# Cross keys and values of the even batches projected in the quantising stage of a decoder layer, with changes behind the attention

### What does this kernel compute?

```python
ln_out = _ln(hidden_states, ln_w, ln_b)
q  = _ln(fp8_linear(ln_out, wq))     # 8 groups x 2 heads x 128
k  = _ln(fp8_linear(ln_out, wk)); v = fp8_linear(ln_out, wv)
core = _gqa(q, k, v)
qx = _ln(fp8_linear(ln_out, wqx))
kvx = einsum('bsi,oi->bso', cond, w_kv_x)      # cond is ctx_2048, float32
kx, vx = split(kvx, 2); kx = _ln(kx per group)
xout = _gqa(qx, kx, vx)
cat = concatenate([core, xout])
return einsum(fp8(cat), wproj) * scales
# third sublayer: residual + silu(h @ W_in.T + mod * (h @ A) @ B) * up @ W_down.T
# mod = 0.1 * tanh(causal attention @ A)
```

### Which lines change?

The quantising stage gets a new class `ContextKeys`. It loads the key and value weights of the cross attention and the contexts of the even batches, splits both, projects 16 combinations of a pair of groups and an even batch in two halves of 128 tokens (32 events of 12 matmuls), and stores them. Its events are spread over the items of the stage. `attend` skips the projection of keys and values for these units and reads loaded tiles instead; it has two buffers instead of three for the projected inputs, and three instead of five for its output. The transposes of the quantising stage use 6 instead of 8 banks, its output 3 smaller buffers. Behind the attention: four instead of two buffers for the residual rows of the projection; the first batch of the modulation is loaded and normalised in the projection stage; the block that cleared `b_raw` alone is gone, and the clearing stands in the modulation; `ln` is loaded there, too; the splitting of `b_raw` is cut in two parts and placed behind the first weights; the last group of rows of the MLP is done in two halves.

Parts of the diff:

```diff
-        self.NX, self.NKV, self.xs_d, self.A = 3, 3, xs_d, A
+        self.NX, self.NKV, self.xs_d, self.A = 3, 2, xs_d, A
...
+class ContextKeys:
+    UNITS = [(half, b, i) for half in range(2) for b in range(0, NB, 2) for i in range(2)]
+    EVENTS = 2 * len(UNITS)
...
+    def load_weights(self, sp, pair):
+        wait(sp, self.ready, pair - 1)
+        cut = HPG * HD2
+        for k in range(KB):
+            sp.dma_start(self.raw[pair % 2][:, k, :, :],
+                         self.A["w_cross"][GP * pair:GP * pair + GP, k * P:(k + 1) * P, cut:cut + 2 * HD2].rearrange("g p c -> p g c")
+                         ).then_inc(self.raw_in[pair % 2], 16)
+    def load_context(self, sp, v):
+        wait(sp, self.c_lo_ready, v)
+        b = 2 * (v % (NB // 2))
+        sp.dma_start(self.craw[:, :, :], self.A["ctxT"].rearrange("(k p) n -> p k n", p=P)[:, :, b * SEQ:(b + 1) * SEQ]
+                     ).then_inc(self.c_in, 16)
+    def store(self, sp, e):
+        (half, b, i), j = self.UNITS[e // 2], e % 2
+        sp.wait_ge(self.evacuated[j], e // 2 + 1)
+        sp.dma_start(self.kvx_d[2 * half + i, b // 2, :, j, :], self.out[e % 3][:, :]).then_inc(self.stored[e % 3], 16)
...
+    def sum_rows(self, dve, pair):
+        dve.wait_ge(self.raw_in[pair % 2], 16 * KB * (pair // 2 + 1))
+        self.nc.vector.tensor_reduce(self.sums[:, pair % 2, :], self.raw[pair % 2][:, :, :, 0:HD2].rearrange("p k g c -> p (k g) c"),
+                                     axis=AX.X, op=ALU.add).then_inc(self.summed, 1)
+        dve.wait_ge(self.summed, pair + 1)
+        self.nc.vector.tensor_scalar(self.means[:, pair % 2, :], self.sums[:, pair % 2, :], 1.0 / HD2, None, ALU.mult
+                                     ).then_inc(self.meaned, 1)
+    def centre(self, pool, pair):
+        pool.wait_ge(self.meaned, pair + 1)
+        keys = self.raw[pair % 2][:, :, :, 0:HD2].rearrange("p k g c -> p (k g) c")
+        self.nc.gpsimd.tensor_tensor(keys, keys, self.means[:, pair % 2, :].unsqueeze(2).to_broadcast([P, KB * GP, HD2]),
+                                     ALU.subtract).then_inc(self.centred, 1)
...
+    def high(self, act, pair):
+        act.wait_ge(self.centred, pair + 1)
+        if pair >= 2:
+            act.wait_ge(self.done, self.EVENTS // 2 - 2 * (3 - pair))
+        for src, hi, lo in self.parts(pair):
+            last = self.nc.scalar.copy(hi, src)
+        last.then_inc(self.hi_ready, 1)
+    def low(self, dve, pair):
+        dve.wait_ge(self.hi_ready, pair + 1)
+        for src, hi, lo in self.parts(pair):
+            last = self.nc.vector.tensor_tensor(lo, src, f32(hi), ALU.subtract)
+        last.then_inc(self.ready, 1)
+    def high_context(self, act, v):
+        act.wait_ge(self.c_in, 16 * v + 16)
+        wait(act, self.done, 4 * (v - 1))
+        self.nc.scalar.copy(self.c_hi[v % 2][:, :, :], self.craw[:, :, :]).then_inc(self.c_hi_ready, 1)
+    def low_context(self, pool, v):
+        pool.wait_ge(self.c_hi_ready, v + 1)
+        self.nc.gpsimd.tensor_tensor(self.c_lo[v % 2][:, :, :], self.craw[:, :, :], f32(self.c_hi[v % 2][:, :, :]), ALU.subtract
+                                     ).then_inc(self.c_lo_ready, 1)
+    def project(self, pe, e):
+        (half, b, i), j, v = self.UNITS[e // 2], e % 2, e // 4
+        pe.wait_ge(self.ready, 2 * half + i + 1)
+        pe.wait_ge(self.c_lo_ready, v + 1)
+        wait(pe, self.evacuated[j], e // 2)
+        tok = slice(j * P, (j + 1) * P)
+        for k in range(KB):
+            for y, (c, w) in enumerate(((self.c_hi, self.hi), (self.c_hi, self.lo), (self.c_lo, self.hi))):
+                last = self.nc.tensor.matmul(self.ps[j][:, :], c[v % 2][:, k, tok], w[:, i, k, :],
+                                             start=(k == 0 and y == 0), stop=(k == KB - 1 and y == 2))
+        last.then_inc(self.done, 1)
+    def evacuate_wait(self, eng, e):
+        eng.wait_ge(self.done, e + 1)
+        wait(eng, self.stored[e % 3], 16 * (e // 3))
+    def evacuate_by_act(self, act, e):
+        self.evacuate_wait(act, e)
+        self.nc.scalar.copy(self.out[e % 3][:, :], self.ps[e % 2][:, :]).then_inc(self.evacuated[e % 2], 1)
+    def evacuate_by_dve(self, dve, e):
+        self.evacuate_wait(dve, e)
+        self.nc.vector.tensor_copy(self.out[e % 3][:, :], self.ps[e % 2][:, :]).then_inc(self.evacuated[e % 2], 1)
...
+        def events(q):
+            return [e for e in range(X.EVENTS) if 32 + 5 * e + (10 if 2 * e >= X.EVENTS else 0) in range(8 * q, 8 * q + 8)]
+        def by_dve(e):
+            return e % 4 == 3
+        LAST = max(q for q in range(40) if events(q))
+        WEIGHTS_IN, SUMS, HIGHS = {6: 2, 7: 3}, {1: 0, 2: 1, 10: 2, 11: 3}, {2: 0, 3: 1, 13: 2, 14: 3}
+        TRANSPOSES = {4: 1, 13: 2, 20: 3}
+        LOWS = {3: 0, 4: 1, 13: 2, 14: 3}
+        CONTEXTS_IN, CONTEXTS = {0: 1, 3: 2, 5: 3, 9: 4, 11: 5, 14: 6, 16: 7}, {2: 0, 4: 1, 7: 2, 9: 3, 13: 4, 15: 5, 18: 6, 20: 7}
...
+            X.centre(pool, 0)
+            X.centre(pool, 1)
+            X.low_context(pool, 0)
+            R.inverse_deviation(pool, 1)
+            R.normalise_by_pool(pool, 1, range(J))
+            X.low_context(pool, 1)
+            X.low_context(pool, 2)
+            R.inverse_deviation(pool, 2)
+            R.normalise_by_pool(pool, 2, range(J // 2))
+            X.low_context(pool, 3)
+            R.normalise_by_pool(pool, 2, range(J // 2, J))
+            X.centre(pool, 2)
+            X.centre(pool, 3)
+            X.low_context(pool, 4)
+            R.inverse_deviation(pool, 3)
+            R.normalise_by_pool(pool, 3, range(J // 2))
+            X.low_context(pool, 5)
+            R.normalise_by_pool(pool, 3, range(J // 2, J))
+            X.low_context(pool, 6)
+            X.low_context(pool, 7)
...
+            for e in range(X.EVENTS):
+                if e in TRANSPOSES:
+                    transpose_rows(TRANSPOSES[e], range(KB))
+                X.project(pe, e)
...
-            for q in range(total + AHEAD):
+            for q in range(LAST + 1):
                 if q < total:
                     n, i, h = ITEMS[q]
                     scale(q)
-                if q >= AHEAD:
+                if q in HIGHS:
+                    X.high(act, HIGHS[q])
+                if q in CONTEXTS:
+                    X.high_context(act, CONTEXTS[q])
+                if AHEAD <= q < total + AHEAD:
                     magnitude(q - AHEAD)
+                for e in events(q):
+                    if not by_dve(e):
+                        X.evacuate_by_act(act, e)
...
-    NX, NKV, NV, NCAT = U.NX, U.NKV, 3, 5
+    NX, NKV, NV, NCAT = U.NX, U.NKV, 3, 3
...
+        kvr, kvr_in = [m.sb(f"kvr{i}", [P, J, 2 * KC]) for i in range(2)], [m.sem(f"kvr_in{i}") for i in range(2)]
...
+        def projected(d):
+            return d >= SELF and d % 2 == 0
+        def slot(d):
+            return (d - SELF) // 2
+        def units_here(d):
+            return d if d <= SELF else SELF + (d - SELF) // 2
+        def keys_values(d, j):
+            return kvr[slot(d) % 2][:, j, :] if projected(d) else pkv_ps[:, :]
+        def wait_keys(eng, d, j):
+            if projected(d):
+                eng.wait_ge(kvr_in[slot(d) % 2], 16 * (slot(d) // 2) + 16)
+            else:
+                eng.wait_ge(kv_done, J * units_here(d) + j + 1)
...
+                if projected(d):
+                    if slot(d) >= 2:
+                        sp.wait_ge(k_normed, J * (d - 4) + J)
+                        sp.wait_ge(v_ready, J * (d - 4) + J)
+                    sp.dma_start(kvr[slot(d) % 2][:, :, :], kvx_d[pair, b // 2]).then_inc(kvr_in[slot(d) % 2], 16)
+                    return
...
-                if not exists(d):
+                if not exists(d) or projected(d):
...
-                                        pkv_ps[:, 0:KC].rearrange("p (s c) -> p s c", c=HD2),
+                                        keys_values(d, j)[:, 0:KC].rearrange("p (s c) -> p s c", c=HD2),
...
-        x, y = [raw[:, i, :] for i in range(2)], [raw[:, 2 + i, :] for i in range(2)]
+        x, y = [raw[:, i, :] for i in range(NR)], [m.sb(f"y{i}", [P, D])[:, :] for i in range(2)]
...
+            for i in range(2):
+                sp.wait_ge(y_out[i], 16)
+            M.load(sp, 0)
...
+            M.squares(dve, 0)
             for p in TAIL:
                 post(p)
+                if p == TILES - 2:
+                    M.normalise(dve, 0)
...
-        with nc.Block() as block:
-            @block.gpsimd
-            def _(pool):
-                nc.gpsimd.memset(b_raw[:, :], 0.0).then_inc(b_zero, 1)
-                pool.wait_ge(b_zero, 1)
...
+        raw = [W.raw[:, 2 * i:2 * i + 2, :].rearrange("p s (k c) -> p (s k) c", c=FC) for i in range(2)]
+        raw.append(m.sb("raw2", [P, KB, FC])[:, :, :])
         b_raw = m.sb("b_raw", [MROWS, FF])
+        ln = m.sb("ln", [P, 2, KB])
...
+                sp.dma_start(ln[:, :, :], A["ln4"]).then_inc(ln_in, 16)
+                sp.wait_ge(b_zero, 1)
...
```

(77 more changed lines are left out.)

363 lines of the change are left out of this document (215 added, 148 removed).

### Where does the old version spend its time?

How to read it: one execution, slowest core, us unless ns; L and a number is a source line. 1 busy time by engine, 2 the same in 40 slices (tenths; PEclk the granted TensorE clock), 3 DMA queues, 4 the chain that set the end, 5 groups by cost and what they waited for, 6 DMA issues and landing times. The chain is left out here.

```text
span 2743.0 us, 45235 instructions
## 1 busy us (share of the span) xinstructions
PE 2465.9 (90%) x15656; PEld 2093.0 (76%) x15672; DVE 1886.9 (69%) x3144; ACT 1555.3 (57%) x3854; POOL 1098.6 (40%) x1104
## 2 busy tenths in 40 slices
PE   6788712999999999999999979986999799999998
PEld 4566512898898988888888768865999688888886
DVE  5999876888888887777766679775998712121222
ACT  3999865777777776676766644223777512121211
POOL 2233152666666665555655500442443211111111
PEclk7999855999999999999999989997999899999999
DMA  4211238445455544343333134334321222222112
GB/s 166 111 49 47 90 97 265 155 155 175 154 162 156 176 144 145 108 137 108 100 107 95 60 106 150 103 104 142 100 78 38 90 86 95 75 96 73 62 62 92
DMA packets 210273, 309.47 MB, mean 113 GB/s; under 512 B 46880, under 2 KB 137632, under 8 KB 201504
## 3 DMA queue, kind: packets, MB, share of 16 engines
q1 hardware_dynamic: 210048, 306.59, 34.5%
HBM read 236.09 MB, written 70.45 MB: 112 GB/s over the span
## 5 line engine op out<-in xcount | busy, mean ns | idle before, releaser
L2771 POOL TENSOR_TENSOR s_a_r<-s_a_f,s_a_r 128x512 fp32r<-128x512 f32 x64 | 82.5, 1289 | 459.1 <-ACT s_a_r L2850 459.1
L1462 PE MATMUL at_pq_ps<-pa_w_hi,pa_xq 128*128 128x512 f32 x512 | 212.2, 414 | 32.8 <-POOL at_k_sq L1753 30.9
L2933 DVE TENSOR_TENSOR s_a_f<-s_g_s,s_u_ps 128x512 f32<-128x512 f32 x64 | 44.0, 688 | 286.6 <-PE s_u_ps L2802 264.7
L1631 ACT ACTIVATE ro_x<-at_s_ps,at_nmax 128x256 f32<-128x256 f32 x512 | 236.7, 488 | 5.2 <-DVE at_nmax L1820 5.2
L1641 ACT CAST at_pT_hi<-at_pT_ps 128x1024 fp32r<-128x1024 f32 x128 | 130.2, 1017 | 176.5 <-PE at_pT_ps L1545 176.5
L1706 POOL TENSOR_TENSOR at_q_rs<-at_q_var,at_half 128x4 f32<-128x4 f32 x128 | 128.9, 1007 | 240.4 <-DVE at_q_var L1776 240.4
L1820 DVE TENSOR_REDUCE at_nmax<-at_s_ps 128x4 f32<-128x1024 f32 x128 | 156.6, 1223 | 76.6 <-PE at_s_ps L1528 70.9
L1713 POOL TENSOR_TENSOR at_k_rs<-at_k_var,at_half 128x2 f32<-128x2 f32 x128 | 146.0, 1141 | 143.7 <-DVE at_k_var L1783 143.6
L1462 PE MATMUL at_pq_ps<-pa_w_lo,pa_xq 128*128 128x512 f32 x512 | 201.4, 393 | 0.0
L2791 PE MATMUL s_g_ps<-ff_xT,s_w 128*128 128x512 f32 x768 | 192.0, 399 | 9.5 <-DVE s_w L2861 9.5
L2802 PE MATMUL s_u_ps<-ff_xT,s_w 128*128 128x512 f32 x768 | 189.1, 395 | 0.0
(11 more groups left out here) (298 smaller groups left out, 7826.4 us busy)
## 6 DMA issues: line engine op xcount, KB each, us to landing
pa_xkv<-xs SPq DMA_DIRECT2D x64, 1024.0 KB, 5.0
pa_xq<-xs SPq DMA_DIRECT2D x64, 512.0 KB, 3.9
ff_xT<-xnT SPq DMA_DIRECT2D x32, 1024.0 KB, 6.8
cat<-at_cat SPq DMA_DIRECT2D x128, 128.0 KB, 1.8
sh_raw<-cat SPq DMA_DIRECT2D x64, 256.0 KB, 2.8
xs<-qi_xo SPq DMA_DIRECT2D x48, 256.0 KB, 2.8
sh_raw<-in_wproj SPq DMA_DIRECT2D x32, 256.0 KB, 3.2
xnT<-s_xT SPq DMA_DIRECT2D x16, 512.0 KB, 4.0
```

What stands on the lines that cost most here:

```text
L1462: last = nc.tensor.matmul(pq_ps[j][:, :], xq[d % NX][:, k, tok], w[:, par, k, 0:QC], start=(k == 0 and y == 0), stop=(k == KB - 1 and y == 1))
L1631: last = nc.scalar.activation(e[u][:, i, :], s_ps[:, i, :], ACT.Exp, bias=nmax[u][:, i:i + 1], accum_out=den[u][:, i:i + 1])
```

### How long did it take before?

| | |
|---|---|
| time, median of 3 | 2745.22 us |
| time of the profiled execution | 2745.0 us |
| span of its profile | 2743.0 us |
| PE busy | 2465.9 us, 90% |
| DVE busy | 1886.9 us, 69% |
| ACT busy | 1555.3 us, 57% |
| POOL busy | 1098.6 us, 40% |
| HBM read, written | 236.09 MB, 70.45 MB |

### Faster or slower?

The edit cost 1.2% of the run time.

The changed kernel takes 2778.19 us (median of 4 runs, 2771.89 to 2782.81) against 2743.1 us for the kernel before in the same comparison: a ratio of 1.0121, 95% interval 1.0104 to 1.0138. It is slower by 35 us, where 2679 us was forecast.

A forecast was written before the change was run, and what follows sets the result against it. The prediction took TensorE to bound the cross half of the attention, and summed 2745 - 92 + 18 + 28 - 20 = 2679 us, between 2652 and 2708 us 8 times in 10.

The forecast's parts named there:

- TensorE is the bound of the cross half: In the attention's cross half TensorE is busy for all of 1200 to 1400 us, against VectorE 147 us and ScalarE 137 us.
- 32 projections of 2.9 us leave it: In the cross half, 32 key and value projections of the even batches leave TensorE's path, taking 92 us off.
- TensorE still leads, and waits 0.55 us more per unit: Per cross unit, TensorE needs 14.5 us against VectorE's 12.8 us; extra waits of 0.55 us add 18 us in all.
- The quantising stage grows by 28 us: The 32 projections moved into the quantising stage, with their splits, sums, evacuations and 16 MB more traffic, lengthen it by 28 us.
- If TensorE stays at half clock there, the stage grows by 110 us and the kernel is slower: Quantising stage: projections take twice 92 us, giving 2768 us with waits of 25 us; slower was given chance 0.04.
- The changes behind the attention give 20 us: Back half: earlier loads, earlier first normalisation, the split off the front and the halved tail give back about 20 us.

### Why was the prediction wrong?

The kernel was forecast 66 us faster and came out 35 us slower (ratio 1.0121, 1.0104 to 1.0138). The main cause is that the moved projections cost more where they went than they gave back where they left: the quantising stage grew by 75.5 us (start of the attention at 546.4 instead of 470.9 us), and the cross half, which lost 92 us of TensorE's work, became shorter by 25 us only (31 units from 553.4 to 528.2 us). Both parts were tested: with the stores of projected keys moved up in the program the kernel took 2761.58 us, with two steps of VectorE put last in a cross unit 2755.81 us, and with both 2740.55 us. With the changes behind the attention alone the kernel took 2732.47 us, so the move by itself costs 46 us.

The forecast was off by 104 us of the profiled span, in three places: the quantising stage grew by 75.5 us instead of 28 us (47.5 us), the attention became shorter by 28 us instead of 74 us (46 us), and what lies behind it by 9 us instead of 20 us (11 us).

- **TensorE is the bound of the cross half.** Right before the change (200 us busy of 200). **32 projections of 2.9 us leave it.** Right: 2.9 us each, before and after. **TensorE still leads, and waits 0.55 us more per unit.** This step failed. It compared sums, 14.5 us of TensorE against 12.8 us of VectorE in a unit, and looked at one short chain. A cross unit fell from 17.88 us (the forecast had read 17.4 us, counting 32 units where 31 stand) to 17.11 us, not to the 15 us that the step gives, because from the end of the scores VectorE has 4.2 us of work in a fixed order (row maximum, low values, scaled keys, scaled queries, low part of the probabilities) before TensorE may go on, and TensorE has 2.5 us to fill it. The projections of keys and values had hidden that. Over 31 units TensorE stood still for 38.7 us, 1.2 us per unit more than before instead of the 0.55 us allowed, and its granted clock was at half for 34 us of them, a term that the sum had at nothing; an estimate from these 34 us is that they cost at most half as much, 17 us. With values and keys put behind the other two steps the kernel took 2755.81 us instead of 2778.19 us, and a unit 16.35 us; with only the low part moved up, ahead of the scaled queries, it took 2807.09 us. With values and keys last the granted clock of the cross half also went back from 0.97 to full. That order gave back 22 of the 46 us; 27.9 us of standing still remained, and what would take them away was not tried.
- **The quantising stage grows by 28 us.** This is the second step that failed, by as much as the first (47.5 us). The forecast had added up extra work (20 us for VectorE, 30 us for ScalarE, 92 us of projections, 16 MB of transfers) and set a growth of 28 us beside it without working it out. The amounts for ScalarE (29 us more) and the transfers (15.5 MB more) were right; VectorE had 34 us more, because its old steps also took about 14 us more, mostly beside GpSimd's new subtractions. What was left out is how the engines wait for one another. Cutting the matmuls to one of twelve (the kernel then leaves out most of each projection) moved the start of the attention by 3.3 us only. Leaving out the stores as well took off another 32.9 us, the copies 5.6 us, and 33.7 us remain with the loading, centring and splitting of weights and contexts alone. A store of projected keys stood in the sync engine's program behind the wait for a quantised item, so it was issued about 10 us after its copy; ScalarE and VectorE waited 65 us for the three buffers, and their items and with them the next stores came later. Putting these stores ahead of that wait brought the kernel to 2761.58 us and the start of the attention from 546.4 to 527.5 us. The rest of what the stores cost, some 14 us, is not taken apart.
- **If TensorE stays at half clock there, the stage grows by 110 us and the kernel is slower.** The outcome was on that side, but not by this way: the clock was full in the windows from 400 to 440 us, and 0.83 and 0.74 in the two after them, where TensorE waited; and with one matmul of twelve left the stage was shorter by 3.3 us only.
- **The changes behind the attention give 20 us.** Right in direction, too large: 12 us, shown by the kernel that has them alone (2732.47 us); in the changed kernel's profile what lies behind the attention is 9 us shorter. The gap before the modulation shrank from 19.1 to 15.8 us, the one before the gated MLP from 9.5 to 5.2 us, and the tail behind the last matmul from 12.7 to 9.6 us.

With the stores moved up and VectorE's order changed the kernel took 2740.55 us, 38 us less than as changed and level with the kernel before (ratio 0.9987, 0.9976 to 0.9999). What stays open is the 34 us of preparation: VectorE has 9.8 us of splits and 4.8 us of sums more, ScalarE 16 us, GpSimd 28 us. With preparation alone VectorE was busy for 26.9 us more in the stage, some 13 of them in its old steps, which ran slower beside GpSimd's subtractions. These numbers point to VectorE as what sets the 34 us, but no run shows it.

### What carries over to other kernels?

Work that an idle engine could do is not free in a stage whose other engines are nearly full: count what the work hangs on their queues (splits, copies, buffers, and where in the program of the storing engine each store stands), not the matmuls. Look also at what a helper engine's new instructions do to the old ones beside them. And when work leaves the engine that sets the pace, look at each place where it stood and lay the other engines' steps between release and need end to end: a filler of 2.9 us, with 2.5 us of other work, hid a chain of 4.2 us. Then put the steps that nobody waits for behind those that somebody does, and check that everything the next instruction needs is among the latter.

### What did the runs show of the hardware?

- The granted clock of TensorE fell to half in ten short stretches of the cross half, 34 us in all, in a stage where TensorE is still busy for 92% of the time. There were 15 waits of 1.9 to 2.3 us, and each stretch began within 1.1 us of the end of one of them. Before the change, where no wait was over 0.5 us, and with values and keys last, where none of the cross units' waits was over 1.1 us, it was full throughout. Of the Trainium skill, the page "TensorE: Matmul & The Clock Gate" (Part 1, What's actually happening) says that the throttled state is the default and that activity releases it; the trace agrees in so far as the stretches went with the waits, though only ten of the 15 waits had one.
- The scaled keys cost VectorE 0.41 to 0.43 us each when they are read from PSUM, and 0.83 us in the median, up to 1.43 us, when they are read from the loaded tile in SBUF. Of the 32 instructions from SBUF the four that had no GpSimd instruction beside them took 0.42 us and the other 28 took 0.81 us or more; the 31 from PSUM took 0.41 to 0.42 us, all of them beside a GpSimd instruction. Lines of the kernel after, 1060 to 1590 us (busy us, mean ns, idle before):

```profile
L2021 DVE TENSOR_TENSOR at_kn<-at_kvr,at_k_rs 128x256 f32<-128x256 f32 x31 | 26.7, 862 | 0.0
...
L2021 DVE TENSOR_TENSOR at_kn<-at_pkv_ps,at_k_rs 128x256 f32<-128x256 f32 x31 | 12.9, 415 | 0.0
```

  The Trainium skill says in "GPSIMD Engine Reference", in its table of specifications, that GpSimd shares its SBUF interfaces with VectorE and that VectorE instructions with two SBUF inputs contend for them. The trace agrees: the keys from SBUF have two such inputs and run mostly while GpSimd splits queries and keys, the ones from PSUM have one. The extra 0.4 us stood in the chain that TensorE waited for. In the quantising stage VectorE's step with two inputs in SBUF went from 1.2 us to 2.5 to 2.9 us beside the new subtractions on GpSimd.
